# Last layer's top-1 experts: every expert on every token, or tokens sorted into blocks of their own expert

### Which function is being tuned?

```python
x = x + jnp.tanh(g_xattn[3]) * _L3_xattn_ref(_layernorm(x), ctx, ctx, ...)
x = x + jnp.tanh(g_ffn[3]) * _L3_ffn_ref(_layernorm(x), ...)

def _L3_ffn_ref(x, rms_w, gate_w, W1, b1, W2, b2):    # W1 (8, 128, 512), W2 (8, 512, 128)
    xn = x * jax.lax.rsqrt(jnp.mean(x * x, axis=-1, keepdims=True) + 1e-6) * rms_w
    scores = jax.nn.softmax(jnp.einsum('btd,ed->bte', xn, gate_w), axis=-1)
    top1_idx, top1_score = jnp.argmax(scores, axis=-1), jnp.max(scores, axis=-1)
    out = jnp.zeros_like(xn)
    for e in range(8):
        h = jax.nn.silu(jnp.einsum('btd,df->btf', xn, W1[e]) + b1[e])
        ye = jnp.einsum('btf,fd->btd', h, W2[e]) + b2[e]
        out = jnp.where((top1_idx == e)[..., None], ye, out)
    return out * top1_score[..., None]
```

### What was edited?

In the last sublayer each half sorts its tokens by the expert they take. TensorE counts ranks with one-hot matmuls, and VectorE turns them into a row number per token: the first 128 tokens of expert e go to block e, those beyond to one of three overflow blocks (11 blocks of 128 rows). GpSimd scatters the normalised rows to DRAM by four indirect DMAs; SyncE reads the blocks back, and fetches weights and biases of the overflow blocks' experts by a register's value. TensorE transposes the blocks, and each goes through the two layers of one expert (4 and 4 matmuls with 128 columns); the results go to DRAM, GpSimd gathers them back in token order by four indirect DMAs, and VectorE adds them into X. The row buffers in DRAM are zeroed at the start, and more constants are made there. ORDER is another string, and GpSimd's inverse square roots follow it too.

```diff
+J3 = 3
+B3 = E3 + J3
...
 ORDER = """
-01010100101010101001001010100101010010010101010101101001001100101010110101100100001010001000101000t0
-0100t00t00ttt000t1t0101101010tt10110ttt1t01010101010011010100110f01010f10110010100101001010010100111
-01110010111100f0100101000100110000101100110100110100101010101110011001010001100001101011011011010001
-100010110010101010111010000111011111111111111111111111111111111
+01001100101010010110100100100101010011001t0101010110t01010101010010110101011tt0100100000tt0001000100
+10tt0t00000011001t00tt11011010101010101101t01t0101010100110101000100100f10010100010101f001010100100f
+1111110010010010110110101101101101100100101100110110010110110101110001111110110111010101101001010011
+110000101110100011011111111111111
...
-        b2rows = sb("b2rows", [8, P])
+        b2rep = sb("b2rep", [P, E3, P])
+        ovw1 = [w12n[:, 0:12, :].rearrange("p (b f) d -> p b (f d)", b=J3), w12n[:, 24:36, :].rearrange("p (b f) d -> p b (f d)", b=J3)]
+        ovw2 = [w12n[:, 12:24, :].rearrange("p (b k) d -> p b k d", b=J3), w2t[:, 0:12, :].rearrange("p (b k) d -> p b k d", b=J3)]
+        ovb2 = [w2t[:, 12:15, :], w2t[:, 15:18, :]]
...
+        xs_rows = [nc.dram_tensor(f"xs_rows{u}", [B3 * P, P], F32).ap() for u in range(2)]
+        ys_rows = [nc.dram_tensor(f"ys_rows{u}", [B3 * P, P], F32).ap() for u in range(2)]
...
+        GROUPS3 = ((0, 4), (4, 8), (8, B3))
+        def tokens_in(u):
+            return big[:, u, :, :].rearrange("p a (b d) -> p (a b) d", d=P)
+        def tokens_t(u):
+            return qm[:, u, :, :].rearrange("p a c -> p (a c)")
+        def inner(u, b):
+            return big2[:, u, HC * (b % 2):HC * (b % 2 + 1)].rearrange("p (j s) -> p j s", j=4)
+        def tmp4(u):
+            return tmp[:, u, :].rearrange("p (t d) -> p t d", t=HT)
...
+            sp.wait_ge(S("pool"), 6)
+            for u in range(2):
+                load(xs_rows[u].rearrange("(b p) d -> p b d", p=P), big2[:, 0:1, 0:P].to_broadcast([P, B3, P]), "zeroed")
...
+            def l3_ffn(L, u):
+                yield
+                yield
+                yield
+                sp.wait_ge(S(f"scattered{u}"), 16 * HT)
+                for g, (b0, b1) in enumerate(GROUPS3):
+                    sp.dma_start(tokens_in(u)[:, b0:b1, :], xs_rows[u].rearrange("(b p) d -> p b d", p=P)[:, b0:b1, :]).then_inc(S(f"xs{u}_{g}"), 16)
+                yield
+                need(sp, "ej7", u)
+                sp.wait_ge(S("wt_ps"), n_groups)
+                for v in range(2):
+                    sp.wait_ge(S(f"down{v}"), E0 + E1)
+                for j in range(J3):
+                    e = sp.value_load(ej[0:1, u, j:j + 1], min_val=0, max_val=E3 - 1)
+                    sp.dma_start(ovw1[u][:, j, :], a["L3_ffn_W1"][bass.ds(e, 1)].rearrange("o p f -> (o p) f")).then_inc(S(f"ov{u}_{j}"), 16)
+                    sp.dma_start(ovw2[u][:, j, :, :], a["L3_ffn_W2"][bass.ds(e, 1)].rearrange("o (k p) d -> p (o k) d", p=P)).then_inc(S(f"ov{u}_{j}"), 16)
+                    sp.dma_start(ovb2[u][:, j, :], a["L3_ffn_b2"][bass.ds(e, 1)].to_broadcast([P, P])).then_inc(S(f"ovb{u}"), 16)
+                yield
+                yield
+                yield
+                yield
+                for s in range(B3):
+                    for g in range(2):
+                        if s == 4 * g + 5:
+                            store(u, g)
+                    yield
+                store(u, 2)
+                yield
+                yield
+            def store(u, g):
+                b0, b1 = GROUPS3[g]
+                sp.wait_ge(S(f"y7_{u}"), g + 1)
+                sp.dma_start(ys_rows[u].rearrange("(b p) d -> p b d", p=P)[:, b0:b1, :], tokens_in(u)[:, b0:b1, :]).then_inc(S(f"ys{u}"), 16)
...
+            def l3_ffn(L, u):
+                rsqrt()
+                yield
+                yield
+                yield
+                need(pool, "pos7", u)
+                pool.wait_ge(S("zeroed"), 32)
+                for t in range(HT):
+                    nc.gpsimd.indirect_dma_start(xs_rows[u], bass.IndirectOffsetOnAxis(ap=pos[:, u, t:t + 1], axis=0),
+                                                 XN[:, tok(t, u), :], None).then_inc(S(f"scattered{u}"), 16)
+                yield
+                for _ in range(4 + B3):
+                    yield
+                yield
+                pool.wait_ge(S(f"ys{u}"), 48)
+                for t in range(HT):
+                    nc.gpsimd.indirect_dma_start(tmp4(u)[:, t, :], None, ys_rows[u],
+                                                 bass.IndirectOffsetOnAxis(ap=pos[:, u, t:t + 1], axis=0)).then_inc(S(f"yg{u}"), 16)
+                yield
...
+            def l3_ffn(L, u):
+                yield
+                turn_x(7, u)
+                yield
+                need(pe, "xT7", u)
+                for t in range(HT):
+                    last = mm(bank(u, 3)[:, 16 * t:16 * t + E3], XNT[:, cols(u, t)], w_r13[:, 1, :])
+                made(last, "lg7_ps", u)
+                yield
+                need(pe, "oh7", u)
+                for t in range(HT + 1):
+                    o = bank(u, 3)[:, 64 + 16 * t:64 + 16 * t + E3]
+                    for k in range(t):
+                        mm(o, ones_b[:, :], ohb[:, u, k, 0:E3], k == 0, False)
+                    last = mm(o, tri_b[:, :], ohb[:, u, t, 0:E3], t == 0, True)
+                made(last, "rk7_ps", u)
+                yield
+                yield
+                for g, (b0, b1) in enumerate(GROUPS3):
+                    pe.wait_ge(S(f"xs{u}_{g}"), 16)
+                    if g == 1:
+                        need(pe, "ej7", u)
+                    if g == 2:
+                        pe.wait_ge(S(f"tx{u}"), 1)
+                    for b in range(b0, b1):
+                        last = nc.tensor.transpose(bk(u, 2 + g % 2)[:, b - b0, :], tokens_in(u)[:, b, :], ident[:, :])
+                    last.then_inc(S(f"tp{u}"), 1)
+                    yield
+                def up(b):
+                    for g, (b0, _) in enumerate(GROUPS3):
+                        if b == b0:
+                            pe.wait_ge(S(f"tx{u}"), g + 1)
+                    if b < E3:
+                        pe.wait_ge(S(f"ld_e3_{b}"), 32)
+                    else:
+                        pe.wait_ge(S(f"ov{u}_{b - E3}"), 32)
+                    w = w3a[:, b, :] if b < E3 else ovw1[u][:, b - E3, :]
+                    if b >= 2:
+                        pe.wait_ge(S(f"h7_{u}"), b - 1)
+                    for j in range(4):
+                        last = mm(bk(u, b % 2)[:, j, :], w[:, P * j:P * (j + 1)], tokens_t(u)[:, P * b:P * (b + 1)])
+                    last.then_inc(S(f"up7_{u}"), 1)
+                def down(b):
+                    pe.wait_ge(S(f"h7_{u}"), b + 1)
+                    if b == 0:
+                        pe.wait_ge(S(f"tx{u}"), len(GROUPS3))
+                    if b == 8:
+                        pe.wait_ge(S(f"y7_{u}"), 1)
+                    for j in range(4):
+                        w = w3b[:, b, j, :] if b < E3 else ovw2[u][:, b - E3, j, :]
+                        last = mm(bk(u, 2 + b // 4 % 2)[:, b % 4, :], inner(u, b)[:, j, :], w, j == 0, j == 3)
+                    last.then_inc(S(f"dn7_{u}"), 1)
+                for b in range(B3):
+                    up(b)
+                    if b:
+                        down(b - 1)
+                    yield
+                down(B3 - 1)
+                yield
+                yield
...
+            def l3_ffn(L, u):
+                yield
+                take_x(7, u, col("L3_ffn_rms_w"))
+                yield
+                need(act, "rd7", u)
+                made(nc.scalar.activation(sc[:, u, 8:12, 0:8], sc[:, u, 8:12, 0:8], ACT.Exp), "re7", u)
+                yield
+                yield
+                yield
+                for g, (b0, b1) in enumerate(GROUPS3):
+                    act.wait_ge(S(f"tp{u}"), g + 1)
+                    nc.scalar.activation(tokens_t(u)[:, P * b0:P * b1], bank(u, 2 + g % 2)[:, 0:P * (b1 - b0)], ACT.Copy,
+                                         scale=col("L3_ffn_rms_w")).then_inc(S(f"tx{u}"), 1)
+                    yield
+                for b in range(B3):
+                    act.wait_ge(S(f"up7_{u}"), b + 1)
+                    if b >= 2:
+                        act.wait_ge(S(f"dn7_{u}"), b - 1)
+                    if b == E3:
+                        need(act, "cw7", u)
+                    for j in range(4):
+                        bias = col("L3_ffn_b1", 4 * b + j) if b < E3 else bsel[:, u, 4 * (b - E3) + j:4 * (b - E3) + j + 1]
+                        last = nc.scalar.activation(inner(u, b)[:, j, :], bk(u, b % 2)[:, j, :], ACT.Silu, bias=bias)
+                    last.then_inc(S(f"h7_{u}"), 1)
+                    yield
+                yield
+                yield
...
+            def l3_ffn(L, u):
+                made(norm_x(7, u, 1e-6), "xn7", u)
+                yield
+                yield
```

(184 more changed lines are left out.)

21 lines of the change are left out of this document (8 added, 13 removed).

### What did one profiled run look like?

One profiled execution on the slowest core, in us unless ns is written; L12 is line 12 of the kernel. 1 busy time (PEld: TensorE's weight loads), 2 busy tenths in 40 slices (PEclk: granted clock), 3 DMA queues, 4 the chain that ended last, 5 costly groups with the idle time before them and its releaser, 6 DMA issues.

```text
span 657.8 us, 9369 instructions
## 1 busy us (share of the span) xinstructions
PE 581.0 (88%) x3315; PEld 439.7 (67%) x3315; DVE 407.9 (62%) x1271; ACT 262.5 (40%) x641; POOL 24.4 (4%) x37
## 2 busy tenths in 40 slices
PE   6499999969899999999988775776979789889997
PEld 4399999956566666867777463565556567667775
DVE  3587877775767779557655777876556965361111
ACT  2165545424132226254235521353534247443332
POOL 2000000010000000000000000000100000010000
PEclk9799999979899999999989975989869889989999
DMA  5970000000000000030080000000000000000000
GB/s 92 241 244 1 2 1 1 1 0 1 0 1 1 0 1 1 1 93 1 1 256 0 1 0 1 0 1 0 1 0 1 0 1 1 0 1 17 0 1 17
DMA packets 22292, 16.28 MB, mean 25 GB/s; under 512 B 2043, under 2 KB 20582, under 8 KB 22246
## 3 DMA queue, kind: packets, MB, share of 16 engines
q1 hardware_dynamic: 22246, 15.68, 9.0%
HBM read 15.15 MB, written 0.52 MB: 24 GB/s over the span
## 4 chain that ended last, share of the span: by engine, by line
PE 72%; DVE 17%; issue 3%; ACT 3%; POOL 2%; SPq 2%; DMA 1%; POOLq 0%; DVEq 0%
PE ps L374 65%; PE ps L462 3%; POOL rstd L368 2%; SPq L280 2%; DVE xs L953 2%; DVE st L977 2%; DMA rowv<-in_L_xattn_b 1%; PE ps L416 1%; DVE XN L958 1%; DVE tmp L953 1%; DVE qm L953 1%; DVE X L1164 1%; DVE qm L958 1%; PE ps L399 1%; DVE xs L1211 1%
## 5 line engine op out<-in xcount | busy, mean ns | idle before, releaser
L374 PE MATMUL ps<-XNT,w_big 128*128 128x512 f32 (+1 forms) x344 | 164.1, 610 | 1.9 <-DVE big L953 1.9
L1164 DVE SCALAR_TENSOR_TENSOR X<-ps,cw,X 128x128 f32<-128x128 f32 x208 | 58.4, 343 | 81.6 <-PE ps L374 81.3
L374 PEld LDWEIGHTS ps<-XNT,w_big 128*128 128x128 f32 (+1 forms) x344 | 60.6, 189 | 57.9 <-issue 52.3
L374 PEld LDWEIGHTS ps<-w_big,big 128*128 128x128 f32 (+1 forms) x560 | 68.5, 191 | 12.0 <-issue 12.0
L374 PE MATMUL ps<-w_big,big 128*128 128x128 f32 (+1 forms) x560 | 70.6, 275 | 0.0
L374 PE MATMUL ps<-FB,qm 128*128 128x128 f32 (+1 forms) x256 | 60.4, 361 | 9.0 <-DVE FD L953 9.0
L834 ACT ACTIVATE qm<-ps 128x512 f32<-128x512 f32 (+1 forms) x54 | 32.6, 603 | 82.0 <-PE ps L374 81.7
L809 ACT ACTIVATE big<-ps,nmx 128x128 f32<-128x128 f32 (+1 forms) x88 | 36.3, 417 | 54.5 <-DVE nmx L957 53.3
L374 PEld LDWEIGHTS ps<-w_big,qm 128*128 128x128 f32 (+1 forms) x384 | 48.4, 198 | 5.5 <-issue 3.9
L374 PE MATMUL ps<-w_big,qm 128*128 128x128 f32 (+1 forms) x384 | 51.2, 281 | 0.8 <-ACT qm L841 0.8
L1082 DVE TENSOR_REDUCE sc<-ps 128x2 f32<-128x256 f32 (+1 forms) x64 | 35.5, 555 | 22.3 <-PE ps L374 22.2
(11 more groups left out here) (250 smaller groups left out, 829.9 us busy)
## 6 DMA issues: line engine op xcount, KB each, us to landing
w_big<-in_L_ffn_W SPq DMA_DIRECT2D x16, 256.0 KB, 5.3
w_big<-in_L_ffn_Wg SPq DMA_DIRECT2D x9, 176.0 KB, 3.2
w_big<-in_L_ffn_Wu SPq DMA_DIRECT2D x9, 176.0 KB, 3.1
w_big<-in_L_ffn_Wd SPq DMA_DIRECT2D x9, 128.0 KB, 3.2
w12n<-in_L_ffn_expert_w SPq DMA_DIRECT2D x1, 1024.0 KB, 6.7
C<-in_ctx SPq DMA_DIRECT2D x1, 512.0 KB, 4.1
X<-in_x SPq DMA_DIRECT2D x1, 512.0 KB, 5.4
w12n<-in_L_xattn_W SPq DMA_DIRECT2D x2, 256.0 KB
```

What stands on the lines that cost most here:

```text
L374: return nc.tensor.matmul(o, l, r, start=start, stop=stop)
L1164: last = nc.vector.scalar_tensor_tensor(out=xt, in0=bk(u, 3)[:, t, :], scalar=cw[:, tok(t, u), n:n + 1], in1=xt, op0=ALU.mult, op1=ALU.add)
```

### How long did it take before?

| what | value |
|---|---|
| time, median of 3 | 656.69 us (648.51 to 656.89) |
| profiled execution, first to last instruction | 657.8 us |
| mean granted TensorE clock | 0.938 of full speed |
| busy: TensorE matmul / weight load | 581.0 us (88%) / 439.7 us (67%) |
| busy: VectorE / ScalarE / GpSimd | 407.9 us (62%) / 262.5 us (40%) / 24.4 us (4%) |
| the chain that ended last: TensorE / VectorE | 72% / 17% |

### What was expected?

TensorE was taken to bound the kernel where the change acts. From 657 us, 28 went for half 0 and 14 for half 1's last layer (37 go, 23 come): about 615 us, 8 times in 10 between 596 and 637.

### Did it help?

Change in run time: -2.9%.

The kernel after takes 635.94 us in the median of 4 runs (635.17 to 637.88), against 656.35 us for the kernel before (median of 4 runs, 648.51 to 656.89). The ratio is 0.9707, 95% interval 0.9652 to 0.9762: faster, by 20.4 us where 41 were forecast.

What follows compares the result with a forecast made beforehand.

Steps and rivals of the forecast that it cites:

- the credit for half 0: Half 0's last layer, run beside half 1's earlier layers: 37 us less TensorE work, of which 28 us were counted as gain.
- a stretch bound by TensorE: Where the change acts, TensorE was taken as the limit; half 1's expert matmuls ran 52.08 and 3.85 us without a gap.
- the tail: Half 1's last layer to the kernel's end: 76 us, of which 37 go and 23 come, so about 62 us.
- Scatter and gather: Last layer's indirect transfers: four issues of about 1 us each plus one landing, 6.5 us for each of the two.
- The blocks: New last layer on TensorE, each half: 88 matmuls 21 us, transposes and ranks 4 us, about 25 us instead of 62.
- The rival named in the prediction: Indirect transfers of some 15 us each delay the other half, giving back nearly 40 us: about 654 us; within 2%: 0.08.
- A smaller term: TensorE work of the last layer: from about 62 to 25 us for each half, 37 us less; 88 matmuls at 21 us.

### Why was the prediction half right?

**The main cause of the small gain.** Of the TensorE work that the change removes, only half 1's counts, because only half 1's last layer runs with next to nothing beside it. Half 0's last layer was filler: it ran for the most part in the gaps of half 1's earlier layers, which are chains of short steps on TensorE, ScalarE and VectorE, and what little its removal freed there was lost again to a lower TensorE clock. In the kernel before, leaving out seven of the eight experts in half 0 alone gave 657.3 us against 656.7 (ratio 1.003); leaving out the same seven in half 1 alone gave 605.9 us. In the kernel after, leaving out half 0's last layer altogether gave 637.9 us against 635.9.

**The step that failed** is the credit for half 0. The prediction took half 0's 37 us less TensorE work and counted 28 of it, as half 1 would enter its last layer that much earlier. Half 1 came 6.7 us earlier, at 575.1 instead of 581.8 us, and with the new layer in the old interleaving it came 3.2 us later, at 585.0 us. Single entry times move by some 5 us between executions (581.8 and 577.2 us in two kernels with the same program up to there), but the gain is the work of the new ORDER: with it half 1 ends its fifth sublayer at 481 to 483 us in two traces, with the old one at 489 to 494 us in four. Between the traces of before and after this is 12.6 us, while half 0 ends its seventh about 20 us later (at 497.2 instead of 476.9 us), and the end of the kernel does not wait for half 0. Then half 1's next two sublayers take 93.0 us instead of 87.1 and give 5.9 us back.

**What misled.** In half 1's seventh sublayer TensorE was busy 48.4 of 50.1 us, and the chain of waits went through half 0's matmuls for about 23 us of it. The prediction took that for a stretch bound by TensorE. But the gaps were only as full as the work that had been laid into them. With half 0's last layer left out of the kernel after, and so no work of half 0 beside it, the same sublayer took 54.9 us with TensorE busy for 25.0. A chain that is followed back through a full engine names the work that stood ahead in its queue, though the next step may have been hardly ready any sooner: half 1's transposes there started 0.8 us after VectorE had delivered. The Trainium skill (Perfetto Trace Analysis, section Identifying the Most-Contended Engine) calls matmul busy time no good measure of how close TensorE is to its limit, and takes the use of its peak rate and the weight loads' share instead. In this trace matmul busy time hardly tells the sublayer whose gaps were filled (48.4 of 50.1 us) from half 1's last layer between 597 and 649 us, which TensorE really binds (52.0 of 52.0 us). The weight loads would not have told the two apart either: 34.7 of 50.1 us (69%) in the one, 36.9 of 52.0 us (71%) in the other.

**The clock took back the rest.** With its gaps empty TensorE was granted 0.62 to 0.75 of full speed in half 1's seventh sublayer, against 0.99 before. Eight records with 256 columns took 3.7 us instead of 2.0, as at 1.2 GHz instead of 2.4. This is how a sublayer with less work in it came to take as long or longer: with seven of half 0's experts left out of the kernel before it took 53.8 us instead of 50.1, with half 1's own matmuls at 23.9 us instead of 15.7. At the old clock it would have taken about 45.6 us (estimate: 53.8 less the 8.2 more that these matmuls took, which all lie on its chain). So half 0's matmuls had held half 1 up by about 4.5 us there, and by the same sum by at most 4.2 us in the sixth sublayer (37.0 us before; 38.9 without the seven experts, with half 1's own matmuls 6.1 us longer). That is under 9 us of the 28 that the prediction counted, and the clock took them back. No run kept the clock up without the work, so this split remains an estimate. The Trainium skill (TensorE: Matmul & The Clock Gate, section Part 1: The HAM clock gate) says that the throttled clock is the default and that activity releases it. The granted clock in these rows, lower where TensorE has less to do, agrees with that.

**The step that held** is the tail. Forecast as 76 less 37 plus 23, 62 us, it took 58.4. Scatter and gather were put at 6.5 us each and measured 6.1 and 6.3. The blocks were put at 25 us with transposes and ranks and took 24.6 from the first transpose to the last matmul. The shorter tail is 17.6 of the 24.3 us that the profiled execution gained.

**The rival named in the prediction** was indirect transfers of 15 us each that hold the other half up behind them. By its own terms (8.5 us more than forecast, for four transfers) it would have given back 34 us, not nearly 40. They took some 6 us each. Half 0's ranks and read-back did hold half 1 up, by 4.6 us in its seventh sublayer, but after that half 1 was 3.9 us quicker at a higher clock; and leaving out half 0's last layer with all its transfers changed the time from 635.9 to 637.9 us, the wrong way for the rival.

**A smaller term.** TensorE's busy time fell by 61.9 us, not by 74. The new layer's blocks, put at 21 us for each half, took 24.7 (49.4 us over both), which is 7.4 us more. Half 1's own matmuls in its seventh sublayer, at the lower clock, took 20.7 us instead of 15.7.

### What carries over to other kernels?

When two halves are interleaved on static programs, work taken out of the half that runs ahead can be worth nothing until the halves are laid anew. Here only what was taken out of the last half's tail counted at once; moving the trailing half forward by another interleaving brought 12.3 us more (648.2 to 635.9). Before a full engine is called the bound, ask how long the chain beside it takes with that engine empty: leave the filler out of one half and look at when the other half's next layer begins. An interleaved schedule that loses its filler can also lose TensorE's clock, so count the chain's own matmuls at the lower clock.

### What was not expected of the hardware?

Work that hardly anything waits for paid for itself through the clock. Two kernels that differ only in seven of half 0's eight experts, some 54 us of its matmuls (estimate: 7/8 of 62 us), took the same time, 656.65 and 657.29 us, and half 1's sublayer beside that work was 3.7 us faster with it (50.1 against 53.8 us, granted clock 0.99 against 0.66). Likewise the kernel after took no longer (635.9 us) than without half 0's last layer (637.9 us). Whether filler matmuls without a purpose would speed the kernel after was not tried.
